# Attention and expert routing: the second stack half is loaded first, constants last; fixed pads, overlapping last tiles and a lane mask

### What does this kernel compute?

```python
x = x + xattn(layernorm(x), ctx_1024)            # softmax(q k^T + rel_bias) v, then Wo
xf = layernorm(x).reshape(-1, 256)               # 4096 tokens
scores = sigmoid(xf @ gate_weight.T)
sfc = scores + bias                              # choose 4 of 8 groups, then 6 of 32 experts
tw = 2.5 * chosen_scores / sum(chosen_scores)
for e in range(32):
    routed += combine[:, e, None] * (silu(xf @ g[e].T) * (xf @ u[e].T) @ dn[e].T)
x = x + routed + shared_expert(xf)
```

### Which lines change?

In the head of the attend block the second half of batch 0's stack is now the first transfer and `wo` follows the first stack of batch 1. TensorE no longer waits for `wo` and the bias tables before it goes on with batch 0's maxima; it waits for the bias tables after them, for the constants at batch 1, and for `carry` at batch 2.

For the experts, 128 pad rows now stand at the fixed beginning of each region, and rows start behind them (`carry` starts at P + 1). So the pad rows are stored in batches 1 to 7, and no store depends on the counts. A last tile that is not full no longer reads past the last row: it starts earlier, so that it ends at the last row, and overlaps the tile before it or the pads. A fourth column of the tile table says by how many lanes it overlaps; `twice` holds 1 << 20 for those lanes, and the experts' loop takes the bitwise or of it with each row's weight and index, in place of a copy. The table takes seven steps more.

```diff
-            tiletab=dram("tiletab", [3, P, 2], I32),
+            tiletab=dram("tiletab", [4, P, 2], I32),
...
+            twice = held.enter_context(nc.sbuf_tensor("twice", [P, 2 * P, 2], I32))
...
-T_LAST = 19
...
-def attend(nc, a, sc, c, r, passed, ident, identb, near, nearb, qs, ks, tiles, weights, weights_in, spare, acc, ready):
+T_LAST = 26
+PAD_BY = 5
...
+def attend(nc, a, sc, c, r, passed, ident, identb, near, nearb, qs, ks, tiles, weights, weights_in, spare, acc, ready, twice):
...
-        padrow, padidx = rt("padrow", [P, ROWW]), rt("padidx", [P, NE], I32)
+        padrow, step_ = rt("padrow", [P, ROWW]), rt("step", [P, NE])
...
-        num, start, tab_i = rt("num", [P, 2]), rt("start", [P, 2]), rt("tab_i", [P, 3, 2], I32)
+        num, start, tab_i = rt("num", [P, 2]), rt("start", [P, 2]), rt("tab_i", [P, 4, 2], I32)
+        seen, lane = rt("seen", [P, 2 * P], I32), rt("lane", [P, 1])
...
-        def pad(eng, experts):
...
-            with eng.Fori(experts.start // 4, experts.stop // 4) as e4:
-                for e in range(4):
-                    at = eng.value_load(padidx[0:1, bass.ds(e4 * 4 + e, 1)], min_val=0, max_val=PADS - P)
-                    eng.dma_start(sc["slots"][bass.ds(at, P), :], padrow[:, :]).then_inc(r["pads"], 16)
...
+            load_stacks(sp, sc, qs, ks, c["stack"], 0, 0, 1)
...
-            sp.dma_start(wo[:, :, :], a["wo"].rearrange("(c p) e -> p c e", p=P)).then_inc(c["once"], 16)
...
-            load_stacks(sp, sc, qs, ks, c["stack"], 0, 0, 1)
...
+            sp.dma_start(wo[:, :, :], a["wo"].rearrange("(c p) e -> p c e", p=P)).then_inc(c["once"], 16)
...
+                if n == 1:
+                    sp.wait_ge(r["padrow"], 1)
+                    sp.dma_start(sc["slots"][PADS:PADS + P, :], padrow[:, :]).then_inc(r["dummy"], 16)
+                for e in range(PAD_BY * (n - 1), min(PAD_BY * n, NE)) if n >= 1 else ():
+                    sp.dma_start(sc["slots"][e * REG:e * REG + P, :], padrow[:, :]).then_inc(r["pads"], 16)
...
-            sp.wait_ge(r["padrow"], 1)
-            sp.dma_start(sc["slots"][PADS:PADS + P, :], padrow[:, :]).then_inc(r["dummy"], 16)
...
-            pad(sp, range(NE // 2))
...
-            sp.dma_start(tiles[:, :, :], sc["tiletab"].rearrange("w p c -> (w p c)").rearrange("(o w i) -> o w i", o=1, w=3)).then_inc(r["tiles"], 16)
-            pad(sp, range(NE // 2, NE))
+            sp.dma_start(tiles[:, :, :], sc["tiletab"][0:3].rearrange("w p c -> (w p c)").rearrange("(o w i) -> o w i", o=1, w=3)).then_inc(r["tiles"], 16)
+            sp.dma_start(seen[:, :], sc["tiletab"][3].rearrange("p c -> (p c)").rearrange("(o i) -> o i", o=1).to_broadcast([P, 2 * P])).then_inc(r["tiles"], 16)
...
-            sp.wait_ge(r["tiles"], 16)
+            sp.wait_ge(r["tiles"], 32)
...
-                step(lambda: v.tensor_scalar(padidx[:, :], carry[:, :], -1.0, None, ALU.add))
-                step(lambda: v.scalar_tensor_tensor(held[:, :], carry[:, :], -1.0, regions[:, :], ALU.add, ALU.subtract))
+                step(lambda: v.scalar_tensor_tensor(held[:, :], carry[:, :], -float(P + 1), regions[:, :], ALU.add, ALU.subtract))
...
-                step(lambda: v.tensor_scalar(tab_i[:, 0, :], start[:, :], float(PADS), None, ALU.min))
+                step(lambda: v.memset(step_[:, NE - 1:NE], float(PADS)))
+                step(lambda: v.tensor_sub(step_[:, 0:NE - 1], carry[:, 1:NE], carry[:, 0:NE - 1]))
+                step(lambda: v.tensor_tensor(ind2[:, :, :], ind[:, :, :], e3(step_[:, :]), ALU.mult))
+                step(lambda: v.tensor_reduce(num[:, :], ind2[:, :, :], X, ALU.add))
+                step(lambda: v.tensor_scalar(num[:, :], num[:, :], carry[:, 0:1], -float(P + 1), ALU.add, ALU.add))
+                step(lambda: v.tensor_scalar(start[:, :], start[:, :], float(P), None, ALU.add))
+                step(lambda: v.tensor_tensor(num[:, :], start[:, :], num[:, :], ALU.min))
+                step(lambda: v.tensor_sub(tab_i[:, 3, :], start[:, :], num[:, :]))
+                step(lambda: v.tensor_scalar(tab_i[:, 0, :], num[:, :], float(PADS), None, ALU.min))
...
+                v.wait_ge(r["tiles"], 32)
+                v.tensor_scalar(twice[:, :, 1], seen[:, :], lane[:, 0:1], float(1 << 20), ALU.is_gt, ALU.mult).then_inc(r["end"], 1)
...
-            v.wait_ge(r["init"], 11)
-            v.wait_ge(r["once"], 6 * 16)
-            v.tensor_copy(before[:, :], before32[:, :]).then_inc(r["init"], 1)
-            v.tensor_scalar(carry[:, :], regions[:, :], 1.0, None, ALU.add).then_inc(r["init"], 1)
-            v.wait_ge(r["init"], 13)
...
+                if n == 1:
+                    v.wait_ge(r["init"], 13)
+                    v.wait_ge(r["once"], 6 * 16)
+                    v.tensor_copy(before[:, :], before32[:, :]).then_inc(r["init"], 1)
+                    v.tensor_scalar(carry[:, :], regions[:, :], float(P + 1), None, ALU.add).then_inc(r["init"], 1)
+                if n == 2:
+                    v.wait_ge(r["init"], 15)
...
-            g_.wait_ge(init, 11)
+            g_.memset(twice[:, :, :], 0).then_inc(init, 1)
+            g_.iota(lane[:, :], [[0, 1]], base=0, channel_multiplier=1, allow_small_or_imprecise_dtypes=True).then_inc(init, 1)
+            g_.wait_ge(init, 13)
...
-            t.wait_ge(c["once"], 16)
-            t.wait_ge(c["rows"], 64)
-            t.wait_ge(c["near"], NEAR_DONE)
...
-            t.wait_ge(r["init"], 13)
+            t.wait_ge(c["rows"], 64)
+            t.wait_ge(c["near"], NEAR_DONE)
...
+                if n == 1:
+                    t.wait_ge(c["once"], 16)
+                    t.wait_ge(r["once"], 6 * 16)
+                if n == 2:
+                    t.wait_ge(r["init"], 15)
...
-def experts(nc, a, sc, c, c5, passed, ident, tiles, weights, acc, ready):
+def experts(nc, a, sc, c, c5, passed, ident, tiles, weights, acc, ready, twice):
...
-                v.tensor_copy(wi[u][:, :], x[u][:, bass.ds(column + E, 2)]).then_inc(step("wi", u).sem, 1)
+                v.tensor_tensor(wi[u][:, :].bitcast(I32), x[u][:, bass.ds(column + E, 2)].bitcast(I32), twice[:, bass.ds(n, 1), :].rearrange("p o c -> p (o c)"),
+                                ALU.bitwise_or).then_inc(step("wi", u).sem, 1)
...
```

### What does the profiler show before the change?

The page is one execution under the profiler, slowest core; times in us unless marked ns, Lnnn a source line. Parts: engine busy times, 40 slices in busy tenths (PEclk is TensorE's granted clock), DMA queues, the critical chain, the costliest instruction groups (busy, mean ns, idle before and its releaser), DMA issues. The chain is left out here.

```text
span 1279.8 us, 23836 instructions
## 1 busy us (share of the span) xinstructions
PE 1128.7 (88%) x5707; PEld 663.0 (52%) x5708; DVE 803.5 (63%) x2054; ACT 595.3 (47%) x1471; POOL 655.8 (51%) x679
## 2 busy tenths in 40 slices
PE   4589565999999999999997999399999999999876
PEld 1355311344434343434343465288888788888632
DVE  4466265988898989898951444055555555555766
ACT  1345221667666666666676332144444444444300
POOL 0001020436268888888888776055555555555500
PEclk9889755999999999999999999699999999999989
DMA  6968986838284949484421775485555555555798
GB/s 150 174 217 272 255 106 96 99 56 116 45 119 117 164 115 162 122 154 120 107 106 63 316 315 191 139 308 174 171 162 169 171 168 165 167 169 169 259 359 341
DMA packets 121235, 219.07 MB, mean 171 GB/s; under 512 B 19577, under 2 KB 94928, under 8 KB 117988
## 3 DMA queue, kind: packets, MB, share of 16 engines
q1 hardware_dynamic: 96972, 157.36, 50.6%
q0 software_dynamic: 19968, 56.67, 12.3%
q10 hardware_dynamic: 4224, 4.19, 0.9%
HBM read 126.77 MB, written 95.56 MB: 174 GB/s over the span
## 5 line engine op out<-in xcount | busy, mean ns | idle before, releaser
L701 DVE TENSOR_REDUCE at_nm<-at_s 128x1 f32<-128x512 f32 x512 | 325.3, 680 | 82.9 <-PE at_s L1130 79.3
L941 ACT ACTIVATE at_pr<-at_st 128x512 f32<-128x512 f32 x512 | 283.4, 598 | 171.0 <-PE at_st L1144 147.8
L1465 POOL DMA_INDIRECT y<-ex_y,ex_wi x224 | 220.3, 983 | 193.3 <-issue 112.3
L1051 POOL TENSOR_TENSOR at_pr<-at_pr,weights 128x436 f32<-128x436 f32 (+1 forms) x192 | 214.4, 1121 | 143.9 <-ACT at_pr L941 141.6
L1557 PE MATMUL ex_up<-weights,ex_xT 128*128 x896 | 235.7, 386 | 5.6 <-issue 5.5
L1130 PE MATMUL at_s<-weights 96*128 96x512 bf16 x512 | 205.0, 406 | 37.6 <-PEq L242 15.0
L1071 POOL DMA_INDIRECT slots<-rt_rows,rt_slots x192 | 189.5, 987 | 57.6 <-issue 44.9
L1144 PE MATMUL at_st<-weights 111*128 111x512 bf16 x512 | 193.8, 386 | 14.3 <-DVE rt_carry L928 13.5
L1557 PEld LDWEIGHTS ex_up<-weights,ex_xT 128*128 128x128 f32 x896 | 168.2, 192 | 41.1 <-issue 19.9
L1486 ACT ACTIVATE ex_sg<-ex_up 128x128 f32<-128x128 f32 x224 | 62.1, 277 | 210.5 <-PE ex_up L1557 210.5
L1164 PE MATMUL at_o<-at_pr,at_vt 128*32 128x512 f32 x1024 | 136.7, 606 | 9.4 <-POOL at_pr L1051 9.4
(11 more groups left out here) (165 smaller groups left out, 1251.0 us busy)
## 6 DMA issues: line engine op xcount, KB each, us to landing
ex_x<-slots SPq DMA_DIRECT2D x224, 160.0 KB, 2.4
weights<-parts SPq DMA_DIRECT2D x192, 128.0 KB, 7.6
weights<-y SPq DMA_DIRECT2D x16, 1536.0 KB, 13.5
parts<-pr_parts SPq DMA_DIRECT2D x8, 1536.0 KB, 5.6
weights<-in_experts SPq DMA_DIRECT2D x8, 1536.0 KB, 22.1
slots<-rt_padrow SPq DMA_DIRECT2D x33, 160.0 KB, 1.8
pr_x<-in_x SPq DMA_DIRECT2D x8, 512.0 KB, 7.9
pr_cT<-in_ctxT SPq DMA_DIRECT2D x8, 512.0 KB, 8.1
```

The costliest lines, as they stand in the source:

```text
L701: v.reduce_max(nm[:, j:j + 1], sp_[j % 3][:, :], X, negate=True).then_inc(c["mx"].sem, 1)
L941: s.activation(pr[k % 4][:, j, :], st_[m % 3][:, :], ACT.Exp).then_inc(c["ex"].sem, 1)
L1051: g_.tensor_tensor(pr[k % 4][:, :, lo:hi], pr[k % 4][:, :, lo:hi], near[:, h_:h_ + 2, at:at + hi - lo], ALU.mult).then_inc(c["mul"].sem, 1)
L1465: g.indirect_dma_start(sc["y"], bass.IndirectOffsetOnAxis(ap=wi[u][:, 1:2].bitcast(U32), axis=0), y[u % YR][:, :], None, bounds_check=NY - ...
```

### How fast was the old version?

| what | value |
|---|---|
| time, median of 3 | 1280.38 us |
| profiled execution | 1281.8 us, span 1279.8 us |
| TensorE busy | 1128.7 us (88%) |
| VectorE busy | 803.5 us (63%) |
| ScalarE busy | 595.3 us (47%) |
| GpSimd busy | 655.8 us (51%) |
| mean granted TensorE clock | 0.948 |

### Faster or slower?

Faster: a run takes 2.4% less time than it did.

| what | before | after |
|---|---|---|
| time, median | 1280.76 us | 1249.24 us (1248.33 to 1250.36) |
| ratio to before, 95% interval | | 0.9755 (0.9738 to 0.9772) |
| profiled span | 1279.8 us | 1248.3 us |
| first exponent matmul of batch 0 | 212.14 us | 191.15 us |
| last matmul of the attend block ends | 804.76 us | 785.17 us |

The median of before is that of four runs, one of them taken beside the kernel after. The 31.5 us of the spans come from four places. The head of the attend block starts its batches 21.0 us earlier (212.14 less 191.15). From there to the last attend matmul it takes 594.02 us in place of 592.62, 1.4 us more. From the last attend matmul to the experts' first load it is 8.83 us in place of 18.36, 9.5 us less. What is left after that load is 2.4 us shorter.

A forecast was written before the change was run, and what follows sets the result against it. The prediction took TensorE's standing still at two seams, the attention block's head and the way to the experts, as the cost: 1280.4 - 18 - 16.7 + 2 is about 1248 us, 8 in 10 between 1236 and 1264.

The forecast's parts named there:

- The head: forecast 18 us: Head of the attention block: TensorE's waits for stack half and running count go, 22.9 less 5, 18 us off.
- the 5 us left for the later bias tables: Head of the attention block: 5 us kept back because the first batch now starts when bias tables or fed-back maxima are ready.
- the 9 us forecast for the stack's issue: Head of the attention block: the bias tables' raw diagonals come later by the stack's issue, about 9 us, an estimate.
- the stack's wait goes nearly whole: Head of the attention block: loading the second stack half first removes nearly all of TensorE's 9.4 us wait.
- The seam to the experts: forecast 16.7 us: Before the experts: pads stored during the batches save 17.7 us, less about 1 for table steps and mask.
- the scatter ends last: Before the experts: with pads stored during the batches, GpSimd's last scatter ends last; the gap of 17.7 us goes.
- the sum from 820.5 back to 802.8 us: Before the experts: the gap from the last pad group's end to GpSimd's last scatter's end goes, 17.7 us.
- The 1 us charged for the table steps and the mask: Before the experts: added table steps and the mask cost about 1 us of the 17.7 us gained.
- The expert loop: charged 2 us: Expert loop: two to four more register instructions for VectorE's small copy nearly use up its 0.18 us a tile; 2 us added.
- The rival that the new operand makes VectorE the bound: Expert loop: address arithmetic adds 0.2 us for each of 224 tiles, 45 us, ending near 1291 us; slower overall given 0.04.

### Why the prediction held in its number and missed in its steps

The time was forecast as 1248 us and came out as 1249.24 us (ratio 0.9755, 0.9738 to 0.9772). The gain came from two seams at which TensorE had stood still: the head of the attend block, 21.0 us, and the way from it to the experts, 9.5 us. That the number was met so closely is luck. The head gave 3.0 us more than forecast and the seam to the experts 7.2 us less; what follows the first expert load came 2.4 us shorter in place of 2 us longer, and the batches 1.4 us longer. In sum these errors leave 1.2 us.

**The head: forecast 18 us, measured 21.0.** The reason was right: batch 0 waited 9.4 us for the second stack half and 13.5 us for the routing's count behind the constants. The first exponent matmul moved from 212.14 to 191.15 us. With the whole head put back and the experts' part kept, it was at 211.98 us again and the kernel took 1269.31 us on a chip on which the kernel before took 1278.70. The mis-sized term is the 5 us left for the later bias tables: 22.9 us of waits less the 21.0 gained leave 1.9. The tables did come late. The diagonals from which ScalarE makes them landed 12.7 us later (its first cast of them at 181.95 in place of 169.28 us), more than the 9 us forecast for the stack's issue, although their own issue began only 5.1 us later (163.39 in place of 158.27). The tables became what TensorE waits for last, but only for 0.3 us: they and the last scores were ready almost together. With the stack half alone put back behind diagonals and values, the first exponent matmul came at 196.98 us. So the moved waits for the constants, and not the order of the stack, are the larger part: 15.2 of the 21.0 us. The forecast that the stack's wait goes nearly whole missed too: 2.2 us of 9.4 stayed. Against the kernel with the stack half put back, where that wait was 8.4 us, it shrank by 6.1 us, and the first exponent matmul came 5.8 us earlier, as the tables' 0.3 us come in exchange.

**The seam to the experts: forecast 16.7 us, measured 9.5.** The step that failed is "the scatter ends last", and with it the sum from 820.5 back to 802.8 us. Behind the pads stood a second wait that ended not long before them: GpSimd's drain at the end of the block, 7.916 us long in both kernels. Before, it ended at 813.55 us while pads were stored until 820.5, and cost nothing. After, it runs from 784.88 to 792.80 us, with no byte on the DMA engines and no other engine busy, and the first load follows at 794.00. The barrier opens for the others when GpSimd's semaphore comes, at 792.94 us, and two runs show that the drain holds the seam. With six more scatters on GpSimd the load moved 7.9 us later although TensorE ended its part at the same time, and the kernel took 1259.95 us. With one more drain placed earlier, in GpSimd's wait for the last slots, the last drain took 2.01 us and the load came 4.9 us earlier than in the changed kernel. In all three kernels the first load follows 1.2 us behind the drain's end. Removing the pads could therefore give only the distance to the drain (823.12 less 813.55 and the 1.2 us of the barrier: 8.4 us), and about 1.2 us because the last scatter is confirmed sooner without pad stores beside it: from its end to the drain's start it was 2.89 us before, and 1.74 or 1.75 in all five kernels without them there. The 1 us charged for the table steps and the mask did not come either: VectorE had made the mask at 781.67 us, ahead of TensorE's last attend matmul.

The Trainium skill, page "DMA: Bandwidth & Descriptors", section "Anatomy of one DMA — SWDGE (gpsimd) path", puts about 2.0 us of fixed cost on a transfer issued by GpSimd, most of it the confirmation that the last byte has landed. Worked out from that figure, as an estimate, the seam would open some 2 us after the last scatter. The trace agrees in size on the confirmation (1.74 us from the last scatter's end until the wait for it is over and the drain starts), and shows that this is not where the seam ends: 10.86 us pass until the load.

**The expert loop: charged 2 us, measured 1.5 us less.** The rival that the new operand makes VectorE the bound, at 0.2 us a tile, did not come. VectorE's issue before the small operation grew from 96.1 to 115.5 us over 202 waits, 0.10 us each, which is within the 0.18 us a tile that it had waited for TensorE. Two neighbouring tiles of VectorE before, and two after:

```profile
959.67 0.48 DVE L1504 TENSOR_SCALAR ex_y<-ex_dp,ex_wi 128x256 f32<-128x256 f32 x1 [0.17 <-PE ex_dp L1544]
960.59 0.17 DVE L1511 COPY ex_wi<-ex_x 128x2 f32 x1 [0.44 <-issue]
...
961.30 0.48 DVE L1504 TENSOR_SCALAR ex_y<-ex_dp,ex_wi 128x256 f32<-128x256 f32 x1 [0.17 <-PE ex_dp L1544]
```

```profile
930.82 0.48 DVE L1518 TENSOR_SCALAR ex_y<-ex_dp,ex_wi 128x256 f32<-128x256 f32 x1 [0.16 <-PE ex_dp L1559]
931.86 0.16 DVE L1525 TENSOR_TENSOR ex_wi<-ex_x,twice 128x2 int32 x1 [0.55 <-issue]
...
932.45 0.48 DVE L1518 TENSOR_SCALAR ex_y<-ex_dp,ex_wi 128x256 f32<-128x256 f32 x1 [0.17 <-PE ex_dp L1559]
```

The small operation comes 0.12 us later after the weighing of the tile before, and the pitch is 1.63 us in both: TensorE sets it. That the loop as a whole was 1.5 us shorter is no gain of the change: the five kernels with the new operand took between 384.75 and 387.49 us for it, and the kernel before, 386.30, lies between. What goes with its length is TensorE's granted clock (of its two levels 1.2 GHz is written 0.50, and 2.4 GHz 1.00). In the first 20 us from the first load the mean granted clock was 0.83, 0.80, 0.80, 0.77, 0.76 and 0.75 in the six traces whose loops took 384.75, 385.58, 385.90, 386.30, 387.04 and 387.49 us. How long TensorE had stood still before does not order them: 11.1 us of it preceded the 0.83, one 0.80 and the 0.75. No run varied the clock alone.

**What was not foreseen:** from the first exponent matmul to the last attend matmul the changed kernel took 1.4 us more. The pad stores and the longer table are not the cause, since the kernel with the head put back has both and took 592.63 us, as before. Nor is the earlier start: the kernels with six more scatters and with one more drain keep the new head and took 592.60 and 592.33 us. So this loss showed in one trace only, and its cause is open.

### What carries over to other kernels?

When the last wait of a seam is taken away, list what else ends there, the waits that the profile does not count as work among them: the gain is the distance to the next one, here 8.4 us, and 1.2 us by which that one came sooner, in place of the 16.7 that the visible rows gave. A barrier's row names a queue, not always the late engine; delaying one engine by a known amount (six scatters, 7.4 us) and seeing whether the seam moves tells which it is. Loads that nobody needs for a batch belong behind those that somebody waits for, and moving the wait to where the data is used was worth more here than the order of the loads.

### What did the runs show of the hardware?

GpSimd's drain is not a small fixed cost. At the end of the attend block, after 192 scatters and a wait for all of them, it took 7.916 us in the kernels before and after, the same to the nanosecond with and without pad stores beside it; with 198 scatters it took 8.406 us; with another drain ahead of the last 24 it took 2.014 us. At the end of the experts, after 224 indirect writes, it took 1.035 us. So it depends on what GpSimd did since an earlier drain and not on bytes still moving: in the changed kernel nothing moved on the DMA engines meanwhile. Six more scatters made it 0.49 us longer, 0.082 us each, and 24 scatters alone took 0.084 us each. By that rate, an estimate, 7.916 us are the price of some 96 scatters, half of the 192 issued; and the drain ahead of the last 24 ended 5.96 us after its last scatter, the price of some 72 of its 168. In both, 96 are missing. The 1.035 us at the end of the experts would be some 12 of 224, so what the drain counts stays open. The added drain did not remove this time but moved it, into a wait that was there anyway.
